# A graph network on one core: the first layer's last 64-step chunk picks 8 steps by matmul in place of 14

### What does this kernel compute?

```python
phi_all = h @ phi_w.T + phi_b
diff = h[dst] - h[src]
e = diff @ theta_w.T + theta_b + phi_all[src]
out = segment_max(e, dst)
...
m = relu(node_feat[src] + edge_feat)
neigh = segment_sum(m, dst)
out = (1.0 + eps[0]) * node_feat + neigh
```

### Which lines change?

In the first layer the 64-step tail chunk picks 8 steps (four groups) in place of 14 (seven groups); the picked steps are 50 to 57, and steps 58 to 63 are gathered after steps 0 to 49. Its eight histogram batches are dealt to three groups (2, 2 and 4) in place of five. The group numbers and buffer sides that follow are counted anew, since the first layer now has 169 groups in place of 172. The second layer picks as before. In the diff, the places that only pass `pair` on to `side`, or write `TAIL_GROUPS[1]`, are left out.

```diff
@@ -30,7 +30,7 @@
     BATCHES_OF = [(), (0,), (1, 2), (3, 4), (5,), (6, 7), ()]
 
     FIRST_BATCHES_OF = [(2, 3, 4), (5, 6), (7, 8, 9), (10, 11), (12, 13), (14, 15), ()]
-    TAIL_BATCHES_OF = [[(), (0,), (1, 2), (3, 4), (5,), (6, 7), ()], [(), (8, 9), (10, 11), (12, 13)]]
+    TAIL_BATCHES_OF = [[(), (0, 1), (2, 3), (4, 5, 6, 7)], [(), (8, 9), (10, 11), (12, 13)]]
     LAST_BATCHES = (14, 15)
     TAIL_STEPS = sum(TAIL)
     TAIL_BATCHES = [B] * (TAIL_STEPS // B) + ([TAIL_STEPS % B] if TAIL_STEPS % B else [])
@@ -61,13 +61,13 @@
     GROUPS = PICKED // GROUP
     POOLED = T - PICKED
     PICKED_OF = [[PICKED, PICKED - 1], [PICKED, PICKED]]
-    TAIL_PICKED = [PICKED, 8]
-    TAIL_GROUPS = [-(-n // GROUP) for n in TAIL_PICKED]
+    TAIL_PICKED = [[8, 8], [PICKED, 8]]
+    TAIL_GROUPS = [[-(-n // GROUP) for n in of] for of in TAIL_PICKED]
     assert all(-(-n // GROUP) == GROUPS for of in PICKED_OF for n in of)
     KEY_ROWS = MAIN + 2
     KEY_AT = [TAIL_AT[0] + POOLED, TAIL_AT[1] + TAIL[1] - PICKED]
     KEY_HALF = PICKED * P // 2
-    LAYER_GROUPS = MAIN * GROUPS + TAIL_GROUPS[1]
+    LAYER_GROUPS = (MAIN - 1) * GROUPS + sum(TAIL_GROUPS[0])
     LAYER_PICKED = MAIN + 1
     ROUND = 12582912.0
     Q_STEPS = 10
@@ -291,22 +291,22 @@
 
         def rows_done(layer, pair, slot):
 
-            rows_of = [TAIL[0] - TAIL_PICKED[0], TAIL[1] - TAIL_PICKED[1]] + TAIL[2:]
-            all_tail = sum(rows_of[slot::2])
+            rows_of = [[n - m for n, m in zip(TAIL, TAIL_PICKED[of] + [0, 0])] for of in range(2)]
+            all_tail = sum(rows_of[0][slot::2])
             pooled = [T - PICKED_OF[of][slot] for of in range(2)]
             first = [T if (of, slot) == (0, 0) else pooled[of] for of in range(2)]
             main = [(PAIRS - 1) * pooled[of] for of in range(2)]
-            start = sum(first[of] + main[of] + all_tail for of in range(layer)) + first[layer] - (0 if slot else FROM_X)
+            start = layer * (first[0] + main[0] + all_tail) + first[layer] - (0 if slot else FROM_X)
             j = tail_number(pair, slot)
             if j is not None:
-                return 16 * (start + main[layer] + sum(rows_of[slot:j + 1:2]))
+                return 16 * (start + main[layer] + sum(rows_of[layer][slot:j + 1:2]))
             return pair * (16 * pooled[layer]) + 16 * start
 
         def picked_steps(layer, pair, slot):
 
             j = tail_number(pair, slot)
             if j is not None:
-                return TAIL_PICKED[j] if j < 2 else 0
+                return TAIL_PICKED[layer][j] if j < 2 else 0
             return 0 if (layer, slot) == (0, 0) and isinstance(pair, int) and pair == 0 else PICKED_OF[layer][slot]
 
         def picked_groups(layer, pair, slot):
@@ -319,11 +319,12 @@
 
         def group_number(layer, pair, slot):
 
-            return pair * (2 * GROUPS) + (layer * LAYER_GROUPS + (slot - 1 + layer) * GROUPS)
-
-        def side(layer, slot, i):
-
-            return (layer * LAYER_GROUPS + (slot - 1 + layer) * GROUPS + i) % 2
+            short = GROUPS - TAIL_GROUPS[layer][0] if tail_number(pair, slot) == 1 else 0
+            return pair * (2 * GROUPS) + (layer * LAYER_GROUPS + (slot - 1 + layer) * GROUPS - short)
+
+        def side(layer, pair, slot, i):
+
+            return (group_number(layer, pair if isinstance(pair, int) else 0, slot) + i) % 2
 
         def pe_round(layer, pair, slot):
 
@@ -335,8 +336,7 @@
 
         def picked_from(layer, pair, slot):
 
-            j = tail_number(pair, slot)
-            return (T if j is None else TAIL[j]) - picked_steps(layer, pair, slot)
+            return TAIL[1] - TAIL_PICKED[layer][1] if tail_number(pair, slot) == 1 else T - PICKED_OF[layer][slot]
 
         PIECES = T * D // BANK
         assert T * D % BANK == 0
@@ -412,7 +412,7 @@
                     store(slot, t0, n)
 
             def load_srcs(layer, pair, slot):
-                n = picked_steps(layer, pair, slot) * P
+                n = (TAIL_PICKED[layer][1] if tail_number(pair, slot) == 1 else PICKED_OF[layer][slot]) * P
                 start = (pair * 2 + slot + 1) * (PICKED * P) - n
                 sp.dma_start(srcs[:, slot, 0:n], key_all[:, bass.ds(start, n)]).then_inc(srcs_loaded[slot], 16)
 
...
@@ -657,14 +657,14 @@
             for t in range(FROM_X):
                 from_table(x, 0, t, first_gathered)
 
-            def gather(layer, pair, slot, n, first=False, t_first=0):
+            def gather(layer, pair, slot, n, first=False, t_first=0, also=(0, 0)):
 
                 pool.wait_ge(idx_loaded[slot], rounds(layer, pair) * 16)
                 if not first:
                     pool.wait_ge(scanned, at(layer, pair, slot) - 1)
 
                 pool.sem_inc(gather_begun, 1)
-                for t in range(t_first, n):
+                for t in list(range(t_first, n)) + list(range(*also)):
                     from_table((c_dram, x1_dram)[layer], slot, t, gathered[slot])
 
             for layer in range(2):
@@ -679,7 +679,9 @@
                     for slot in range(2):
                         gather(layer, pair, slot, T - picked_steps(layer, pair, slot))
                 for pair, slot, _, n in tail_chunks:
-                    gather(layer, pair, slot, n - picked_steps(layer, pair, slot))
+                    steps = picked_steps(layer, pair, slot)
+                    start = picked_from(layer, pair, slot) if steps else n
+                    gather(layer, pair, slot, start, also=(start + steps, n))
 
                 for slot in range(2):
                     pool.wait_ge(scan_stored[slot], 16 * PER_SLOT * (layer + 1))
...
@@ -800,8 +802,8 @@
                     pick_chunk(0, pair, slot)
             counted = ()
             for slot in range(2):
-                for i in range(TAIL_GROUPS[slot]):
-                    pick_group(group_number(0, PAIRS, slot) + i, side(0, slot, i), group_size(0, PAIRS, slot, i))
+                for i in range(TAIL_GROUPS[0][slot]):
+                    pick_group(group_number(0, PAIRS, slot) + i, side(0, PAIRS, slot, i), group_size(0, PAIRS, slot, i))
                     for b in counted:
                         count_batch(MAIN * BATCHES + b, b % 2, TAIL_BATCHES[b])
                     counted = TAIL_BATCHES_OF[slot][i]
...
@@ -1201,7 +1203,7 @@
                 for slot in range(2):
                     max_picked(pair, slot, pair * (2 * T) + slot * T)
             for slot in range(2):
-                for i in range(1, TAIL_GROUPS[slot]):
+                for i in range(1, TAIL_GROUPS[0][slot]):
                     pick_step(0, PAIRS, slot, i)
                     count_steps(MAIN * BATCHES, TAIL_BATCHES_OF[slot][i], MAIN * T)
                 if slot == 0:
```

More of the change, by code:

```diff
@@ L559, in widen_own @@
                 for i in range(2, picked_groups(layer, pair, slot)):
-                    widen(group_number(layer, pair, slot) + i, side(layer, slot, i), group_size(layer, pair, slot, i))
+                    widen(group_number(layer, pair, slot) + i, side(layer, pair, slot, i), group_size(layer, pair, slot, i))
             def widen_next(layer, pair, slot, i):
@@ L565, in widen_next @@
                     n = picked_groups(layer, pair, slot)
-                    widen(group_number(layer, pair, slot) + n + i, side(layer, slot, n + i),
+                    widen(group_number(layer, pair, slot) + n + i, side(layer, pair, slot, n + i),
                           group_size(layer, pair + slot, 1 - slot, i))
@@ L786, in pick_chunk @@
                 for i in range(picked_groups(layer, pair, slot)):
-                    pick_group(group_number(layer, pair, slot) + i, side(layer, slot, i),
+                    pick_group(group_number(layer, pair, slot) + i, side(layer, pair, slot, i),
                                group_size(layer, pair, slot, i), first=first and i < 2)
@@ L1047, in node_hot_group @@
                 dve.tensor_tensor(
-                    hot_node[:, side(layer, slot, i), :, 0:n, :],
+                    hot_node[:, side(layer, pair, slot, i), :, 0:n, :],
                     src_w[:, 0:w].rearrange("p (g e) -> p g e", g=n).unsqueeze(1).to_broadcast([P, J, n, P]),
@@ L1067, in evacuate @@
                 dve.tensor_tensor(
-                    product, acc[side(layer, slot, i)][:, 0:n, :].rearrange("p g (d r) -> p g d r", d=D),
+                    product, acc[side(layer, pair, slot, i)][:, 0:n, :].rearrange("p g (d r) -> p g d r", d=D),
                     mask[:, i * GROUP:i * GROUP + n, :].unsqueeze(2).to_broadcast([P, n, D, R]),
@@ L1248, in _ @@
             for slot in range(2):
-                for i in range(2, TAIL_GROUPS[slot]):
+                for i in range(2, TAIL_GROUPS[1][slot]):
                     pick_step(1, PAIRS, slot, i)
```

### Where does the old version spend its time?

One profiled execution on the slowest core, in us unless ns is written; L12 is line 12 of the kernel. 1 busy time (PEld: TensorE's weight loads), 2 busy tenths in 40 slices (PEclk: granted clock), 3 DMA queues, 4 the chain that ended last, 5 costly groups with the idle time before them and its releaser, 6 DMA issues.

```text
span 3652.0 us, 44461 instructions
## 1 busy us (share of the span) xinstructions
PE 3135.8 (86%) x15667; PEld 2726.0 (75%) x15667; DVE 2686.7 (74%) x4897; ACT 1011.2 (28%) x590; POOL 2712.7 (74%) x2849
## 2 busy tenths in 40 slices
PE   5899999999999999993059999999999999999800
PEld 5788888888888888882048888888888888888700
DVE  6888888888888888885356767676767676766733
ACT  2122222222222222220123333333333333333200
POOL 7777777777777777774767777777777777777766
PEclk8999999999999999996579999999999999999955
DMA  3221212112121211212122323222232323232311
GB/s 97 44 64 42 65 42 65 42 43 65 42 65 42 65 42 42 65 41 58 34 62 60 100 60 95 63 83 76 71 88 60 99 60 99 60 99 42 89 35 42
DMA packets 122610, 229.06 MB, mean 63 GB/s; under 512 B 57243, under 2 KB 103824, under 8 KB 112961
## 3 DMA queue, kind: packets, MB, share of 16 engines
q0 software_dynamic: 90624, 69.78, 12.5%
q1 hardware_dynamic: 31746, 158.06, 11.8%
q10 hardware_dynamic: 190, 0.59, 0.1%
HBM read 139.14 MB, written 89.10 MB: 62 GB/s over the span
## 4 chain that ended last, share of the span: by engine, by line
POOL 39%; issue 13%; DMA 1%; DVE 1%; ACT 0%; POOLq 0%; DVEq 0%
POOL gath L631 33%; POOL rows_sb L700 6%; DVE scan L1022 0%; DMA gath<-x_rows,idx 0%; DMA rows_sb<-scan_rows,end_sb 0%; DMA scan_rows<-fix,fix_i 0%; DMA fix<-scan_rows,fix_i 0%; DVE scan L1014 0%; ACT gath L589 0%; DVE gath L1107 0%; DMA x_rows<-x_sb 0%; DMA scan_rows<-scan 0%; DMA idx<-src 0%; POOLq L101 0%; DVE rows_sb L1156 0%
## 5 line engine op out<-in xcount | busy, mean ns | idle before, releaser
L779 PE MATMUL ps_c<-table,node_wide 128*128 128x480 f32 (+1 forms) x13800 | 3008.6, 378 | 220.9 <-issue 160.3
L779 PEld LDWEIGHTS ps_c<-table,node_wide 128*128 128x128 f32 x13800 | 2582.6, 190 | 600.5 <-issue 166.1
L631 POOL DMA_INDIRECT gath<-c_rows,idx x1297 | 1229.1, 948 | 426.7 <-issue 394.3
L631 POOL DMA_INDIRECT gath<-x_rows,idx x1303 | 1230.0, 944 | 408.9 <-issue 396.5
L554 ACT ACTIVATE node_wide<-rows_sb 128x2560 fp32r<-128x2560 bf16 (+1 forms) x351 | 810.3, 2309 | 2203.8 <-DVE rows_sb L1047 2203.8
L1067 DVE TENSOR_TENSOR rows_sb<-ps_c,mask 128x960 f32<-128x960 f32 (+1 forms) x351 | 398.4, 1135 | 638.7 <-PE ps_c L779 620.6
L1022 DVE TENSOR_TENSOR_SCAN scan<-ps_t,scan,gath 128x64 f32<-128x64 f32 (+1 forms) x2496 | 610.4, 328 | 3.1 <-ACT gath L589 1.8
L1047 DVE TENSOR_TENSOR rows_sb<-ps_t,threshold 128x2560 bf16<-128x2560 int16 (+1 forms) x351 | 515.5, 1469 | 12.2
L1073 DVE TENSOR_REDUCE gath<-rows_sb 128x96 f32<-128x960 f32 (+1 forms) x351 | 398.8, 1136 | 12.1
L700 POOL DMA_INDIRECT rows_sb<-scan_rows,end_sb x196 | 211.8, 1081 | 62.0 <-issue 59.1
L976 DVE TENSOR_TENSOR hot_both<-ps_t,dst_lo 128x1024 bf16<-128x1024 f32 x208 | 252.1, 1212 | 1.7 <-PE ps_hist L766 1.7
(11 more groups left out here) (121 smaller groups left out, 400.9 us busy)
## 6 DMA issues: line engine op xcount, KB each, us to landing
scan_rows<-scan SPq DMA_DIRECT2D x50, 1536.0 KB
spread<-edge_attr SPq DMA_DIRECT2D x24, 1536.0 KB
gath<-x_rows,idx POOLq DMA_INDIRECT x1303
gath<-c_rows,idx POOLq DMA_INDIRECT x1297
srcs<-src_key SPq DMA_DIRECT2D x37, 448.0 KB, 4.3
srcs<-src_key SPq DMA_DIRECT2D x12, 416.0 KB, 4.3
rows_sb<-scan_rows,end_sb POOLq DMA_INDIRECT x196, 2.4
scan_rows<-scan SPq DMA_DIRECT2D x2, 888.0 KB
```

Source lines behind the costliest of these rows:

```text
L631: pool.indirect_dma_start(gath[:, slot, t * D:(t + 1) * D], None, table, bass.IndirectOffsetOnAxis(ap=idx[:, slot, t:t + 1], axis=0),).the ...
L779: mm = pe.matmul(made if R_OF[j] < R else acc[ring][:, g, :], node_wide[:, ring, j, g, :], table[:, part, j * W_ROW:j * W_ROW + R_OF[j] * ...
```

### What were the times without the change?

| what | value |
|---|---|
| time before, median of 3 runs | 3652.74 us (3649.7 to 3653.44) |
| profiled execution, its time and its span | 3653.82 us, 3652.0 us |
| PE busy | 3135.8 us (86%) |
| DVE busy | 2686.7 us (74%) |
| POOL busy | 2712.7 us (74%) |
| ACT busy | 1011.2 us (28%) |
| mean granted TensorE clock | 0.932 |
| 64-step tail chunk of the first layer: its seventh pick group is reduced by, the second half of its scan ends | 1634.78 us, 1652.84 us |
| first gather of node rows in the first layer's node stage | 1718.35 us |

### What was predicted before the run?

The prediction took PE with DVE to bound the first layer's 64-step tail chunk, with POOL slack. Its walk starts the scan 16 us earlier and everything behind follows, giving 3636.7 us, range 3631 to 3642.

### Did it help?

About level: a run takes 0.44% less time than it did.

The changed kernel takes 3634.89 us (median of 5 runs, 3634.46 to 3638.49) against 3652.74 us for the kernel before (median of 5 runs, 3647.93 to 3655.84). The ratio, which here is that of the means, is 0.9956, 95% interval 0.9941 to 0.9970. The medians differ by 17.85 us, the means by 16.1 us, and the two profiled spans, 3635.1 and 3652.0 us, by 16.9 us.

A forecast was written before the change was run, and what follows sets the result against it.

The forecast's parts named there:

- PE with DVE sets the pace of the stretch: In the first layer's 64-step tail chunk PE with DVE sets the pace and POOL has slack; a pick group takes PE 8.75 us.
- the walk: Step-by-step count of PE and DVE from the second group's reduction at 1588.47 to the last batch's end at 1620.4, before 1636.4.
- One reading on the way to the walk: Before the change, from the second group's reduction at 1588.47 to the seventh's at 1632.44: five groups and six batches, 44 us.
- the six added gathers cost nothing: POOL's 6 more gathers, 7.5 us, do not become the limit; the chunk's 56 have landed by 1619, just ahead of the scan.
- The rival, that the gathers are the limit: POOL, whose gathers fill the chain of waits, is the limit, adding 7.5 us: 3660.2 us; chance of slower 0.02.
- the 16-step chunk's gathers end at 1672.7 us: After the 64-step chunk, POOL's gathers for the 16-step chunk end at 1672.7, ahead of that scan at 1676.
- everything behind moves by the same amount: The last chunk's gathers, the totals, the carries, the node stage and the second layer follow unchanged, 16 us earlier.
- a dip of the granted clock elsewhere: Named as a smaller risk beside run-to-run spread, with no size given.

### Why was the prediction right?

The cause of the 17.85 us: in the first layer's 64-step tail chunk PE sets the pace with DVE close behind, three of seven pick groups go from both at once, and the six steps that go through POOL's gathers instead still land before the scan reads them. From the second group's reduction to the chunk's first scan (the stretch, below) the trace has 48.36 us before and 31.70 us after, 16.66 us less. Before, PE was busy for all of the 48.36 us and DVE for 40.24. That both engines must be relieved is shown: with only PE's matmuls of the three groups cut, the kernel took 3646.69 us against 3653.09 and the stretch shrank by 5.9 us, with DVE busy for 39.94 of its 42.46 us; with only DVE's work on them cut, it took 3652.27 us and the stretch shrank by 1.9 us, with PE busy throughout; with both cut, it took 3642.29 us and the stretch shrank by 14.0 us.

One thing was not tested alone: that the eight histogram batches are dealt to three groups in place of five. The kernel with both cuts keeps the old dealing and got 14.0 of the 16.66 us. Its DVE still has 30.59 us of work in the stretch against 28.22 us in the changed kernel, which is room enough for most of the 2.7 us between them, but no run splits them.

Point by point:

- That PE with DVE sets the pace of the stretch held. The forecast walked both engines step by step and never took one of them as the limit. A sum by PE alone (three groups of 8.75 us, 26 us) would have given 3626.5 us, a sum by DVE alone (12 us) 3640.7 us; the latter lies in the stated range, so the time by itself does not tell the walk from a sum over DVE, and the cut kernels do.
- One reading on the way to the walk was wrong: between the second group's reduction and the seventh's (44 us) the forecast counted five groups and six batches, and the trace has five groups and eight batches. The walk itself does not use that count, so the time is untouched.
- The steps of the walk held to within 1 us: PE ended the fourth group at 1605.5 us (1605.9 forecast), the next chunk's first group at 1614.95 (1615.7), DVE stood still for the histogram count (1.79 us) and ended its last batch at 1619.5 (1620.4), and the scan started at 1619.88 us, 16.95 us earlier than before; 16 us were forecast. The forecast times are 0.4 to 0.9 us late: 0.29 us because the walk began with the kernel before's 1588.47 us (1588.18 in this run), the rest because each hand-over was taken 0.1 to 0.4 us too long.
- That the six added gathers cost nothing held: without them the kernel took 3636.4 us, the same ratio to the kernel before (0.9956). The forecast had the chunk's 56 gathers run from 1546.5 to 1616.5 us and land just ahead of the scan; counted back in the trace they ran from 1546.40 to 1616.00 us. The last of them started at 1615.06 us. The last gather of the layer started at 1686.45 us and the scan that waited for it at 1688.86 us, 2.4 us later, so the 56 had landed by about 1617.5 us (an estimate), 2.4 us ahead of the scan at 1619.88. At 1.25 us a gather that is room for one more, so this change is close to the end of what POOL can take over here. The rival, that the gathers are the limit and the kernel would rise to 3660.2 us, is ruled out. POOL's long share in the chain of waits says nothing of this stretch: followed back from the end, the chain of the kernel before begins only at 1699.30 us. In the stretch itself POOL issued gathers without a pause, both before and after; what it had was a lead over the scan, and behind the stretch idle times of 11.23 and 18.77 us before the change, of which 5.57 us are left. The six gathers' 7.5 us went into these.
- That the 16-step chunk's gathers end at 1672.7 us, ahead of its scan, held: POOL's idle time before the next chunk's began at 1677.73 - 5.57 = 1672.2 us, and the scan of the 16 steps started at 1675.47 us without a wait.
- That everything behind moves by the same amount held roughly. The node rows start 17.69 us earlier; of this, 0.8 us come from a shorter wait for the small load of the rows that the carries mend (5.00 us in place of 5.81). It is also short in the kernels with PE's part cut (5.08 us) and with both cut (5.13), and long with DVE's part cut (5.85). Why was not found, and it is not a lasting gain: at the end the profiled spans differ by 16.9 us again.
- That a dip of the granted clock elsewhere was a risk held in part: the clock did fall behind the relieved stretch (0.84 on average from 1620 to 1631 us), but the changed kernel lost nothing by it up to the layer's last scan, which moved by 17.0 us.
- The time: 3636.7 us forecast, 3634.89 us measured. The size that was off is the walk's 16 us, with 16.95 us at the scan's start. The remaining 0.9 us are within what runs of one kernel differ by (3634.46 to 3638.49 us); by the means the gain is 16.1 us.

"Perfetto Trace Analysis" in the Trainium skill says, in "Identifying the Most-Contended Engine", to take the engine with the highest occupancy and optimize it first, and to judge TensorE's headroom by the busy share of its weight loads. In the stretch before the change PE is that engine (busy 100%, its weight loads 88%, DVE 83%), and its part alone did bring more than DVE's (5.9 against 1.9 us). But that is 5.9 of 16.7 us: the measurement asks for the two engines together.

### What carries over to other kernels?

Where one engine is busy throughout and the engine that takes its results waits only briefly for it (0.9 to 3.4 us at a time here), walk both of them step by step through the stretch: the gain of relieving both is not the sum of relieving each (14.0 us against 5.9 + 1.9). Work that is taken from both can go to a third engine for nothing as long as its results still land ahead of their reader (2.4 us ahead here) and the delay of its later work falls into idle time. And leave the next stage's first input early in the producer's order: with both engines' work cut but the histogram batches still counted ahead of it, DVE waited 2.46 us for it, about half of that for the late start and half for TensorE's lowered clock.

### What did the runs show of the hardware that was not expected?

TensorE's granted clock fell right behind the stretch that was relieved. Two rows of the windows view of the changed kernel, and then one row of the kernel before (window, its length, busy time and count of PE, PEld, DVE, ACT and POOL, granted clock, DMA share, GB/s):

```profile
1615.00:1620.00 5.00, 1.89 (x31) 1.59 (x29) 4.38 (x6) 0.00 (x0) 3.77 (x4) 1.00 0.15 20
1620.00:1631.00 11.00, 10.38 (x45) 8.65 (x42) 10.90 (x34) 0.94 (x1) 8.49 (x9) 0.84 0.16 21
```

```profile
1620.00:1631.00 11.00, 11.00 (x59) 9.63 (x58) 7.57 (x9) 2.79 (x2) 8.31 (x9) 1.00 0.14 22
```

PE was busy for 1.89 of 5 us, the granted clock of the next 11 us averaged 0.84, a mean of time at 2.4 GHz and time at 1.2 GHz, and the same 40 matmuls took 10.32 us in place of 8.74. With PE's matmuls of the three groups cut, where PE mostly waited for DVE, the clock stood at 0.50, the lower level (1.2 GHz), from 1615 to 1620 us, and a batch's 8 matmuls took 1.09 us in place of 0.65; from 1631 to 1643 us, with PE busy throughout, it was 1.00 again. None of it cost time in the changed kernel: DVE was in its 11.8 us of scans then, took the group's product without a wait, and the layer's last scan still started 17.0 us earlier. In the kernels with PE's part cut it did cost some: DVE waited 0.79 us for a group that took 10.3 us in place of 8.75, and with DVE's part cut too about 1.3 us of a wait of 2.46. The Trainium skill's page "TensorE: Matmul & The Clock Gate" says in "What's actually happening" that throttled is the default and that activity releases the clock; both traces agree.
